# Rows gathered by token number in two expert layers, with the shared FFN in pieces and the input in three loads

## The edit

Layer 0: the normed rows are stored to DRAM in token order as they are made, without a zeroed table and without a copy on ScalarE. VectorE builds, for each choice of each sequence, a one-hot of the place in a tile (64 columns) and a one-hot of the tile (32 columns) multiplied by the token number; 32 matmuls add them up in PSUM, which gives the token number of every row of every tile. Each of the 16 steps then gathers its own rows by these numbers with one indirect DMA into one of two row buffers.

Layer 1: rows and residuals are stored in token order. The same kind of one-hots, 75 places wide, in eight matmuls give token numbers and gate weights of all slots; eight row buffers are filled by 16 indirect DMAs issued one after the other ahead of the output's scatters.

The shared FFN of layer 0 runs in eight pieces of 200 columns: two each in the first and second beat of stage A's end, the others around the ranking; its down products and sums stand partly after the token numbers. The input comes in three loads (sequences 0-1, 2-3, 4-7), and the norms of sequences 2 to 7 move from VectorE to ScalarE. The activation tables of Exp and Gelu are loaded by small extra activations, and the exponential for the gates moves behind the expert loop.

```diff
@@ input, SyncE and ScalarE
-            sp.dma_start(x_sb[:, 2 * C:], x_d[:, 2 * C:]).then_inc(s.x_in, 16)
             sp.dma_start(rows4, rows_d).then_inc(s.rows_in, 16)
             load_ctx(2)
             load_weights(3, s.rows_in)
+            sp.dma_start(x_sb[:, 4 * C:], x_d[:, 4 * C:]).then_inc(s.x_in, 16)
...
+            act.dma_start(x_sb[:, 2 * C:4 * C], x_d[:, 2 * C:4 * C]).then_inc(s.x2_in, 16)
...
+            def first_norms(lo, hi):
+                after(act, s.shift0, lo // 2)
+                for n in range(lo, hi):
+                    nc.scalar.activation(row(rows_sb, n), row(x_sb, n), ACT.Identity, bias=shift0[:, n:n + 1],
+                                         scale=rstd0[:, n:n + 1]).then_inc(s.xn_ready, 1)
@@ stage A, VectorE
                 if a == 0:
-                    after(dve, s.x_in, 16)
-                    first_moments(2, NB)
-                if a == 1:
-                    first_norms(2, NB)
+                    after(dve, s.x2_in, 16)
+                    first_moments(2, 4)
+                if a == 2:
+                    after(dve, s.x_in, 16)
+                    first_moments(4, NB)
@@ layer 0, SyncE: rows stored by token; no loads by slot
+            for n in range(NB):
+                after(sp, s.nrm_ready, n + 1)
+                sp.dma_start(xg_dram[n * TOK:(n + 1) * TOK, :], row(rows_sb, n)).then_inc(s.rows_stored, 16)
...
-            after(sp, s.scattered, 16 * TOPK * NB)
-            load_rows0(beat(0, 0))
-            load_rows0(beat(0, 1))
@@ layer 0, GpSimd
-                if a == NB - 1:
-                    after(pool, s.consts2_in, 16)
-                    clear(xg_dram, SLOTS, P, s.zeroed0)
...
-            for k in range(TOPK):
-                pool.wait_ge(s.slots_ready, k + 1)
-                for n in range(NB):
-                    nc.gpsimd.indirect_dma_start(
-                        out=xg_dram, out_offset=bass.IndirectOffsetOnAxis(ap=slots0[:, k * NB + n:k * NB + n + 1], axis=0),
-                        in_=rows_sb[:, n * C:(n + 1) * C], in_offset=None).then_inc(s.scattered, 16)
-            after(pool, s.down_done, 2)
-            clear(xe_dram, NE * CAP, NE * CAP // 10, s.zeroed1)
+            pool.wait_ge(s.rows_stored, 16 * NB)
+            pool.wait_ge(s.index_ready, 1)
+            for n in range(STEPS):
+                after(pool, s.xg_transposed, n - 1)
+                nc.gpsimd.indirect_dma_start(
+                    out=xg[n % 2][:, :], out_offset=None, in_=xg_dram,
+                    in_offset=bass.IndirectOffsetOnAxis(ap=index0[:, n:n + 1], axis=0),
+                    bounds_check=NT - 1, oob_is_err=False).then_inc((s.xg_even, s.xg_odd)[n % 2], 16)
@@ layer 0, VectorE (after the ranks)
+            then(tt(by_choice(tile_hot), each(tilen, TILES), const("halves_first", TOK).unsqueeze(1).to_broadcast([TOK, TOPK * NB, TILES]), ALU.is_equal))
+            tt(by_choice(places), each(place, ROWS0), const("count", TOK)[:, 0:ROWS0].unsqueeze(1).to_broadcast([TOK, TOPK * NB, ROWS0]),
+               ALU.is_equal).then_inc(s.onehots_ready, 1)
+            per_choice = tile_hot.rearrange("p (k n m) -> p k n m", k=TOPK, n=NB)
+            tt(per_choice, per_choice, const("token", TOK).unsqueeze(1).unsqueeze(3).to_broadcast([TOK, TOPK, NB, TILES]), ALU.mult).then_inc(s.onehots_ready, 1)
...
+            after(dve, s.ids_done, 1)
+            nc.vector.tensor_scalar(index0[:, :], bank(7, STEPS), float(NT), None, ALU.add).then_inc(s.index_ready, 1)
@@ layer 0, TensorE
+                if t == NB:
+                    shared_up(0)
+                    shared_up(1)
...
+                if t == NB + 1:
+                    shared_up(2)
+                    shared_up(3)
...
+            for i in range(4, 6):
+                shared_up(i)
             after(pe, s.x1_ready, NB)
+            for n in range(2):
+                shared_down(n)
             after(pe, s.hots_ready, 1)
             ranks(s.rank_done)
+            for i in range(6, PIECES):
+                shared_up(i)
+            for n in range(2, 4):
+                shared_down(n)
+            after(pe, s.onehots_ready, 2)
+            for i in range(TOPK * NB):
+                for half in range(2):
+                    last = mm(bank(7)[half * ROWS0:(half + 1) * ROWS0, 0:STEPS], places[:, i * ROWS0:(i + 1) * ROWS0],
+                              tile_hot[:, i * TILES + half * STEPS:i * TILES + (half + 1) * STEPS], start=i == 0, stop=i == TOPK * NB - 1)
+            last.then_inc(s.ids_done, 1)
+            for n in range(4, NB):
+                shared_down(n)
@@ layer 1, SyncE, GpSimd, ScalarE, TensorE
+                after(sp, s.xn4_made, n + 1)
+                sp.dma_start(xe_dram[n * TOK:(n + 1) * TOK, :], pay[:, n * PAY:(n + 1) * PAY]).then_inc(s.rows_stored, 16)
...
-            for n in range(NB):
-                nc.gpsimd.indirect_dma_start(
-                    out=xe_dram, out_offset=bass.IndirectOffsetOnAxis(ap=slots1[:, n:n + 1], axis=0),
-                    in_=pay[:, n * PAY:(n + 1) * PAY], in_offset=None).then_inc(s.scattered, 16)
+            pool.wait_ge(s.index_ready, 2)
...
+                for m in range(2):
+                    nc.gpsimd.indirect_dma_start(
+                        out=xe_part(e, m, 0, PAY), out_offset=None, in_=xe_dram,
+                        in_offset=bass.IndirectOffsetOnAxis(ap=tokens[:, 2 * e + m:2 * e + m + 1], axis=0),
+                        bounds_check=NT - 1, oob_is_err=False).then_inc(xe_in(e), 16)
...
+            load_table(ACT.Gelu)
...
+            after(pe, s.onehots_ready, 4)
+            for n in range(NB):
+                last = mm(bank(7, 4 * NE, HALF), places1[:, n * HALF:(n + 1) * HALF], slot_hot[:, n * 4 * NE:(n + 1) * 4 * NE],
+                          start=n == 0, stop=n == NB - 1)
+            last.then_inc(s.ids_done, 1)
```

More of the change, by code:

```diff
@@ L51 @@
 LOGITS1 = (3, C)
+SHARED_BANKS = (3, 5, 0, 1)
 WB = 4
-XB = 3
-PAY = 2 * C + 2
+PAY = 2 * C
+PIECES = NB
+PW = 2 * TOK
+PIECE_BANKS = (0, 1, 2, 6)
 WARM = 16
@@ L188, in two_layers @@
         yg = [rc.take(TOPK * C, TOK) for _ in range(YG)]
+        p_sb = [rc.take(KCH * KR, TOK) for _ in range(2)]
         pay = rc.take(NB * PAY, TOK)
@@ L191, in two_layers @@
         w2 = [rc.take(FC1 * C) for _ in range(WB)]
-        xe = [rc.take(2 * PAY, HALF) for _ in range(XB)]
+        early = Region(0, 4 * 2 * PAY)
+        xe = [early.take(2 * PAY, HALF) for _ in range(4)] + [rc.take(2 * PAY, HALF) for _ in range(NE - 4)]
         xeT = rc.take(KC * CAP)
@@ L243, in two_layers @@
         bw = rg.take(KC)
-        sh_sg = work[:, NT:NT + KC * HT]
+        sh_sg = [work[:, work.shape[1] - (k + 1) * PW:work.shape[1] - k * PW] for k in range(4)]
+        rt = Region(2 * C, 4 * C + KC * P + 2 * FF0, work)
+        places = rt.take(TOPK * NB * ROWS0, TOK)
+        tile_hot = rt.take(TOPK * NB * TILES, TOK)
+        beyond = rt.take(TOPK * NB * EDGES0, TOK)
+        pick12 = rt.take(TOPK * NB * NE, TOK)
+        places1 = places[:, 0:NB * HALF]
+        slot_hot = tile_hot[:, 0:NB * 4 * NE]
         rs = Region(0, work.shape[1], work)
@@ L267, in two_layers @@
         rstd0 = sb("rstd0", NB, rows=TOK)
+        shift0 = sb("shift0", NB, rows=TOK)
         bn = {i: sb(f"bn{i}", 6, rows=TOK) for i in (1, 3, 4)}
@@ L275, in two_layers @@
         p_rec = [sb(f"p_rec{i}", 1, rows=TOK) for i in range(2)]
-        be = {n: sb("rt_" + n, NB * NE, rows=TOK) for n in "cent exp probs eq eqm hot1 masked hot2 rows pick1 pick2".split()}
-        tb = {n: sb("rt_" + n, NB, rows=TOK) for n in "max sum rec idx top1 top2 gap egap gden g1 g2 slot1 slot2 pos base kept raw rel relk w".split()}
+        be = {n: sb("rt_" + n, NB * NE, rows=TOK) for n in "cent exp probs eq eqm masked half slothot".split()}
+        hot12 = sb("hot12", TOPK * NB * NE, rows=TOK)
+        be["hot1"], be["hot2"] = hot12[:, 0:NB * NE], hot12[:, NB * NE:]
+        tb = {n: sb("rt_" + n, NB, rows=TOK) for n in "max sum rec idx top1 top2 gap egap gden g1 g2 pos halfno".split()}
+        pairs = {n: sb("rt_" + n, TOPK * NB, rows=TOK) for n in "rank tile place tilen".split()}
         PAD = NB // 2
@@ L464, in _ @@
                 sp.dma_start(out_d[n, :, :], x3(n)).then_inc(s.x3_stored, 16)
[L466 to L478, removed]
+                after(sp, s.xn4_made, n + 1)
+                sp.dma_start(xe_dram[n * TOK:(n + 1) * TOK, :], pay[:, n * PAY:(n + 1) * PAY]).then_inc(s.rows_stored, 16)
+            for e in range(NE - WB):
+                after(sp, s.down1_done, e + 1)
+                load_layer1(e + WB)
             sp.wait_ge(s.x3_stored, 16 * NB)
@@ L494, in first_deviations @@
             def first_deviations(lo, hi):
-                after(pool, s.moments0, 2 * hi + (1 if lo == 0 else 2))
+                after(pool, s.moments0, 2 * hi + 1 + lo // 2)
                 tt(rstd0[:, lo:hi], ve0[:, lo:hi], const("minus_half", TOK).to_broadcast([TOK, hi - lo]), ALU.pow).then_inc(s.rstd0, 1)
[L499 to L505, removed]
```

(110 more changed lines are left out.)

206 lines of the change are left out of this document (84 added, 122 removed).

## What the kernel has to compute

```python
def reference(x, ctx, ...):                     # x (8,100,256), ctx (8,361,256)
    x = x + linear_attention(layernorm(x), ctx) # 16 heads, q and k by softmax, kv summed over the keys
    n = layernorm(x) * gamma + beta             # layer 0 FFN: top 2 of 8 experts, no capacity limit
    gates over the two largest of softmax(n @ router0.T)
    x = x + sum_e comb[:, e] * swiglu(n, gate_up[e], down[e]) + swiglu(n, shared_gate_up, shared_down)
    x = x + attention(layernorm(x) @ W.T + b, ctx @ W.T + b)      # one head
    n = layernorm(x)                            # layer 1 FFN: top 1 of 8 experts, 150 rows for each
    e = argmax(softmax(n @ router1.T)); pos = rank of the token among those of its expert; kept = pos < 150
    y = gelu(buf[e] @ w1[e] + b1[e]) @ w2[e] + b2[e]
    return x + y[e, pos] * (prob * kept)
```

## Where the time went without the edit

| | |
|---|---|
| time, median of 3 runs | 478.14 us (476.1 to 480.88) |
| time of the profiled execution | 480.9 us |
| its span in the profile | 479.1 us |
| TensorE matmul busy | 400.1 us (84%) |
| VectorE / ScalarE / GpSimd busy | 211.8 / 136.8 / 120.6 us |
| chain that ended last, by engine | PE 73%, POOL 6%, DVE 6%, DMA 5%, issue 4%, ACT 2% |
| mean granted TensorE clock | 0.904 |
| DMA moved | 64.31 MB, of it 11.99 MB written to HBM |

### One profiled run, no edit

How to read it: one execution, slowest core, us unless ns; L and a number is a source line. 1 busy time by engine, 2 the same in 40 slices (tenths; PEclk the granted TensorE clock), 3 DMA queues, 4 the chain that set the end, 5 groups by cost and what they waited for, 6 DMA issues and landing times.

```text
span 479.1 us, 7580 instructions
## 1 busy us (share of the span) xinstructions
PE 400.1 (84%) x2440; PEld 319.0 (67%) x2441; DVE 211.8 (44%) x577; ACT 136.8 (29%) x344; POOL 120.6 (25%) x144
## 2 busy tenths in 40 slices
PE   8699999669807999999999998599995009999991
PEld 7588888555603667767767764468884009999991
DVE  2786888535503545445445441346654200122121
ACT  1112222212002243443343342254442003432420
POOL 0345556630660010000000000566510420112122
PEclk9999999757966999999999999869999557999997
DMA  8997750409222038010010000332992250786100
GB/s 263 362 400 267 280 228 1 155 23 369 85 77 87 22 73 190 27 39 22 22 44 22 22 22 13 110 103 87 330 409 100 60 155 1 280 313 239 40 8 21
DMA packets 20622, 64.31 MB, mean 134 GB/s; under 512 B 4105, under 2 KB 11324, under 8 KB 17524
## 3 DMA queue, kind: packets, MB, share of 16 engines
q1 hardware_dynamic: 13926, 50.76, 29.3%
q0 software_dynamic: 4768, 10.27, 7.9%
q10 hardware_dynamic: 1902, 2.94, 1.8%
HBM read 52.42 MB, written 11.99 MB: 134 GB/s over the span
## 4 chain that ended last, share of the span: by engine, by line
PE 73%; POOL 6%; DVE 6%; DMA 5%; issue 4%; ACT 2%; SPq 1%; POOLq 0%; DVEq 0%; ACTq 0%
PE psum L1267 14%; PE psum L1430 8%; PE psum L1441 7%; PE psum L1269 5%; PE psum L1280 5%; PE psum L1279 4%; PE psum L1134 4%; POOL rows_by_slot L552 3%; PE psum L1122 3%; PE psum L1176 3%; PE psum L1156 3%; PE psum L1382 3%; DMA x_sb<-in_x 3%; PE psum L1392 2%; PE psum L1199 2%
## 5 line engine op out<-in xcount | busy, mean ns | idle before, releaser
L1267 PE MATMUL psum<-wres,xgT 128*64 x192 | 88.0, 609 | 1.8 <-DVE xgT L979 1.4
L1269 PE MATMUL psum<-wt,xgT 128*64 128x512 f32 x192 | 87.6, 607 | 0.0
L566 POOL DMA_INDIRECT wres<-results_by_slot,slots x16 | 16.4, 1026 | 129.6 <-DMA results_by_slot<-y_sb 125.7
L1267 PEld LDWEIGHTS psum<-wres,xgT 128*64 128x64 f32 x192 | 25.5, 139 | 34.3 <-issue 33.1
L1279 PE MATMUL psum<-wres,hT 128*64 x192 | 44.1, 379 | 2.3 <-ACT hT L613 2.3
L1280 PE MATMUL psum<-wt,hT 128*64 128x256 f32 x192 | 44.1, 379 | 0.0
L785 DVE TENSOR_TENSOR h_sb<-h_sb,psum 128x256 f32<-128x256 f32 x48 | 20.2, 421 | 52.8 <-ACT h_sb L696 52.8
L1430 PE MATMUL psum<-wres 128*128 128x150 f32 x256 | 37.1, 306 | 0.7 <-DVE wres L1079 0.7
L1430 PEld LDWEIGHTS psum<-wres 128*128 128x128 f32 x256 | 36.0, 203 | 1.1 <-issue 0.9
L775 ACT ACTIVATE wres<-psum,b 128x150 f32<-128x150 f32 x64 | 24.6, 386 | 42.5 <-PE psum L1430 36.1
L984 DVE COPY wt<-wres 128x512 f32 x96 | 36.1, 420 | 0.7 <-issue 0.7
(11 more groups left out here) (180 smaller groups left out, 683.8 us busy)
## 6 DMA issues: line engine op xcount, KB each, us to landing
wres<-in_experts SPq DMA_DIRECT2D x8, 2304.0 KB, 9.1
wres<-in_w SPq DMA_DIRECT2D x16, 1024.0 KB, 8.0
wres<-in_ctx SPq DMA_DIRECT2D x10, 361.0 KB, 3.7
rows_by_slot<-consts POOLq DMA_DIRECT2D x1, 2409.4 KB, 16.4
wres<-rows_by_slot SPq DMA_DIRECT2D x8, 301.2 KB, 3.8
rows_by_slot<-consts POOLq DMA_DIRECT2D x1, 2048.0 KB, 8.7
xg<-rows_by_slot SPq DMA_DIRECT2D x16, 128.0 KB, 2.0
results_by_slot<-y_sb SPq DMA_DIRECT2D x16, 128.0 KB, 1.7
```

Source lines behind the costliest of these rows:

```text
L1267: mm(bank(j, rows=ROWS0), xgT[:, k * P:k * P + ROWS0], gu_part(off, k, j), start=k == 0, stop=k == KC - 1)
L1269: last = mm(bank(j)[ROWS0:P], xgT[:, k * P + ROWS0:(k + 1) * P], wt[j * KC + k][:, :], start=k == 0, stop=k == KC - 1)
```

## On the chip

Change in run time: -5.8%.

The changed kernel takes 451.76 us (median of 4 runs, 448.25 to 452.52), the kernel before on the same chip 479.51 us (median of 4, 476.10 to 481.39): a ratio of 0.9417, 95% interval 0.9375 to 0.9458. The profiled execution took 452.3 us, with a span of 450.4 us and a mean granted TensorE clock of 0.938 (before 0.904). TensorE is now busy for 88% of the span, with 398.4 us against 400.1: waiting went, not work. HBM writes fell from 11.99 to 6.60 MB.

What follows compares the result with a forecast made beforehand. TensorE is busy for 84% of the span, and the change was taken to act where it waits. The gains summed as 12 + 8 + 3 - 1 = 22 us, so 456 us, 448 to 464 in 8 of 10 cases.

Steps and rivals of the forecast that it cites:

- 12 in layer 0's routing: Layer 0, first scatter to first expert matmul: one gather replaces sixteen scatters, first expert matmul near 135, gain 12 us.
- 8 in layer 1 with its first product: Layer 1, router to first up product: 7 us from routing, another 1 us from the early Gelu table.
- 3 in the first beats: First beats: VectorE's 2.06 us after an input wait and part of its 3.61 us of norms leave the path.
- less 1 for added work in stage A's last beats: Draining beats at stage A's end: shared pieces and table loads inside them cost about 1 us.
- The term was put at 7 us: Layer 1 routing: 17.7 us falls to about 11 us with one-hots, 16 records, two gathers, transposes and copy.
- its size for the matmuls that add up token numbers: Layer 0 routing: 32 matmuls, 64 records at the router's 0.12 us each, up to 8 us.
- the remaining shared pieces: Layer 0 routing: with larger one-hots on VectorE, an estimated 2 us beyond the former slot arithmetic.
- 5.0 us, for one gather and the transposes: Layer 0, before the loop: gather issue about 1.1 us, landing 2.7 us, transposes about 1.2 us.
- the early Gelu table: Layer 1's first up product: loading the table early saves another 1 us of its 7.42 us.
- The rest of layer 0's expert loop: Layer 0's expert loop: stays as it is, since a gather has a whole step to land.
- The strongest way to the other side: Layer 0's loop: 16 gathers late, GpSimd held up by VectorE's copies, 2 us a step, about 488 us; slower by over 1%: 0.03.

## Review

### Why the prediction was right, and which terms were off

The prediction said faster, 456 us in 448 to 464, by a sum of 22 us: 12 in layer 0's routing, 8 in layer 1 with its first product, 3 in the first beats, less 1 for added work in stage A's last beats. Measured were 451.76 against 479.51 us, a ratio of 0.9417 (0.9375 to 0.9458). The main cause is the one that it named: sixteen (layer 0) and eight (layer 1) scatters that GpSimd issued one after the other, 1.3 us each, and the table read back no longer stand between router and expert loop. The two traces put 12.5 and 9.1 us of the 28.7 us of span on these two stretches. The 28.7 us are 6.7 more than the sum: 2.7 in the first step of layer 0's loop, for which the sum had no term, 2.1 more in each of layer 1's routing and stage A, and small differences.

**Layer 1 went from 25.4 us to 16.3 us between the router's maximum and the first product (369.40 to 394.79, now 350.26 to 366.57), and most of that is the serial issue.** With the changed kernel's first product made to wait for eight indirect DMAs instead of two, the time rose by 7.1 us to 458.81 and the way from the token numbers to this product by 8.5 us. With three row buffers instead of eight the time stayed at 451.21 us. So it is the number of issues ahead of the first product that counts, not the number of buffers. By the rows of the two traces six issues fewer are 7.8 us, the read-back of the table that is gone 3.5 us and the shorter landing 1.4 us; against them stand 3.8 us for the new one-hots and matmuls. No run tried the read-back by itself. The term was put at 7 us, as 17.7 us from the first scatter less 11 us from the slots (VectorE's arithmetic of each row's place) to the product. These 11 us measured 9.9, with 1.5 us instead of 2 for the one-hots and 2.25 us for the matmuls (1.9 to 3.2 put); the other 1 us is that the first scatter had begun 1.1 us after the slots, which the 17.7 us did not count.

**Layer 0 gained 12.5 us where 12 were put, but not by the sum that was written down; that the two agree so closely is partly luck.** The step that failed is its size for the matmuls that add up token numbers: up to 8 us, from a router record of 0.12 us. The 64 records took 2.07 us, 32 ns each, at a clock of 1.00, and with the shared FFN elsewhere and a clock of 0.50 they took 3.60 us. The router's four records, 0.49 us at a clock of 1.00 too, had just waited for a copy, and a record in a long row of them turned out to cost a quarter of theirs. The Trainium skill, page "TensorE: Matmul & The Clock Gate", section "Wait — 56ns, not 53.3ns?", says that the start-to-start time never drops below about 25 ns however few columns a matmul has; the 32 ns here lie above that. Whether such a floor set them is not shown: each record also has its own load of 64 columns of weights, and at a clock of 0.50 the spacing was 56 ns.

What filled the place instead was the shared FFN. The prediction counted "the remaining shared pieces" under 2 us of VectorE and did not see that TensorE's share of the shared FFN, once the scatters are gone, is itself what the loop waits for. From the token numbers to the loop it put 5.0 us, for one gather and the transposes; 8.7 us passed, with shared products, weight copies and shared sums as the last to end. With all of it put back behind the router the time rose by 12.5 us to 464.27, and from router to loop 33.6 us passed instead of 24.8: only 3.7 us less than before the change. Scatters and shared FFN had been running side by side; to take the scatters away alone pays little. No run moved the shared FFN alone, but in the kernel before TensorE had done with it and stood idle for 13.6 us until the table had been read back, and only the ranks had stood behind a shared product, by about 2 us; an estimate from these rows is that moving it alone would have paid 2 us at most. In the changed kernel the gather is no longer on the path at all: eight indirect DMAs more ahead of it had it issued 11.0 us later and delayed the first expert matmul by 7.7 us, so 3.3 us were slack, and the time rose by 9.8 us to 461.58.

**The first step of the loop gave 2.7 us that the sum did not have.** Windows over it, from the first expert matmul to the hidden transposes of the second step, in the kernel before and then the changed one (us; busy us of PE, PEld, DVE, ACT, POOL; granted clock, DMA share, GB/s):

```profile
147.10:165.81 18.71, 17.83 (x84) 10.09 (x85) 9.46 (x26) 3.02 (x8) 0.00 (x0) 0.88 0.08 26
```

```profile
130.53:146.50 15.97, 15.04 (x84) 8.46 (x85) 7.44 (x21) 3.02 (x8) 1.60 (x2) 1.00 0.17 55
```

The same 84 matmul records take 17.83 and 15.04 us, at 0.88 and 1.00 of the clock, and VectorE has 26 and 21 instructions there, since six weight copies (2.10 us) moved from the start of the step to ahead of the loop. Traces with like clocks price the copies: at 0.88, the changed kernel with eight more gathers, its copies ahead of the loop, took 18.1 us against these 18.7; at 0.91, the changed kernel with the shared FFN put back took 17.7 us, and the kernel before with twelve extra matmuls 18.5. So 0.6 to 0.9 us are the copies, and the rest, about 2 us, goes with the clock. Why the clock is high at once in the changed kernel stays open. With the shared FFN put back it started low (0.66 over the first 4.9 us) after 6.8 us at 1.00 and a gap of 2.43 us; with the input in two loads it was 1.00 at once after 5.2 us at 0.72 and the same gap of 2.43 us. In the kernel before, twelve extra matmuls at full clock, done 3.4 us ahead of the first expert matmul, left it low at its start (0.65).

**Stage A gained 4.1 us where 3 - 1 = 2 were put.** Its last sum of exponentials comes 2.4 us earlier; traces with three input loads have it at 85.5 to 87.3 us, with two at 87.9 to 88.8. In the time the two input loads cost nothing that can be measured (ratio 0.9443, 0.9344 to 0.9541, beside 0.9417), so this term rests on traces alone. The feared 1 us for shared pieces in the last beats did not show, though one ScalarE activation for a table (1.28 us) does stand in the chain there. The stretch took 18.2 to 20.2 us at clocks of 0.89 to 1.00 in five traces with the pieces in it, and 20.1 to 22.7 us at 0.53 to 0.73 in the three without: work put into TensorE's gaps went along with a higher granted clock. The one run that moved the pieces by themselves out of stage A had 22.7 us at 0.53. But the code of the kernel before took 21.9 us at 0.55 in one trace and 20.1 us at 0.73 in another (the one with twelve extra matmuls, which come later), no more than the changed kernel's 20.2. So the 1.7 us of this stretch lie within what one and the same code varies by from trace to trace, and that the pieces raise the clock is likely, not shown.

**One term came as put for another reason, and one as put.** The first up product of layer 1 lost 1.0 us (7.42 to 6.45 us), as put, but the early Gelu table hardly earned it: the product follows the clock. With the table loaded early, it took 6.65, 6.45, 6.16, 5.95 and 5.71 us at granted clocks of 0.64, 0.66, 0.69, 0.72 and 0.75 in the changed kernel and its variants (6.55 us at 0.65 in one more), a product of time and clock of 4.25 to 4.28 us each time. With the table loaded in the middle of it, it took 7.42 us at 0.59 and, in the kernel before with twelve extra matmuls, 5.97 us at 0.76, where 4.27 us over the clock would be 7.2 and 5.6. By this estimate the table is worth 0.2 to 0.4 us, and the rest of the 1.0 us is the clock. The rest of layer 0's expert loop did not change (0.1 us), as put.

**The strongest way to the other side did not occur.** Gathers late in each step by 2 us would have ended at 488 us. GpSimd issued each as soon as TensorE had emptied a buffer, was idle for 108.9 us in front of 14 of them, and the rows landed 2.1 to 5.3 us later, well within a step of about 9 us.

### What to carry to other kernels

Count the indirect DMAs that stand in front of the first consumer: each costs its issue, 1.3 us here, one after the other, so a gather of only what the first step needs beats a scatter of everything, and the rest can be issued while the loop runs. Before taking such a queue away, see what else runs in its shadow: with the shared FFN left behind the router, 19 us of it took the queue's place here, until its pieces were spread over gaps that TensorE had. Price many small matmuls in a row by the spacing of records in a row, not by a short group that waits for its operand.

### What the hardware showed that was not expected

- 64 matmul records with 16 moving columns took 2.07 us at a granted clock of 1.00 (2.4 GHz) and 3.60 us at 0.50 (1.2 GHz): 32 and 56 ns each, every one with its own load of 64 columns of weights.
- The gathers of layer 0's loop (128 rows of 1 KB) landed after 2.1 us at the least, 2.8 us in the median and 5.3 us at the most, and one indirect load of the results in stage C took 8.47 us in the changed kernel's chain:

```profile
321.79 8.47 DMA wres<-results_by_slot,slots
```

- The end of stage A ran at a granted clock of 0.53 to 0.73 without the shared FFN's pieces in TensorE's gaps (three traces), and at 0.89 to 1.00 with them (five).
- The first step of the expert loop began at 1.2 GHz (records 0.85 us apart) although TensorE had been granted 1.00 for 6.8 us until a gap of 2.43 us; in another variant of the kernel it began at 2.4 GHz (0.42 us apart) after 5.2 us at 0.72 and a gap of 2.43 us. What decides between the two, no run here shows.
- The first up product of layer 1, 32 matmul records, took 5.71 to 6.65 us in six traces of one and the same code there, at granted clocks of 0.75 to 0.64.
